# Shared FFN of an attention and mixture-of-experts layer: blocks in pairs on one Trainium2 core, and a new order of the slot

### What is the reference?

```python
# x: (8, 512, 256)
x = x + layernorm(attn(layernorm(x)))   # linear attention, chunks of 128, 16 heads
x = x + layernorm(ffn(layernorm(x)))

def ffn(h):                             # T = 4096 tokens, H = 256
    combined = ...                      # top 2 of 8 experts, INTER = 512
    shared = (silu(h @ w_gate) * (h @ w_up)) @ w_down    # 1024 columns wide
    return combined + shared
```

### Which lines change?

Two blocks of the hidden layer are taken at a time. Piece 0, 2, 4, 6 is now the gates of two blocks, in bank FB0, and piece 1, 3, 5, 7 the ups of the same two, in FB1; before, a piece was gate and up of one block, and pieces took the banks in turn. ACT's Silu, DVE's multiply, ACT's copy to the high half and DVE's subtraction for the low half each work on 512 columns, once a pair, where they worked on 256, once a block. FB0 is free after the Silu, FB1 after the multiply. The matmuls of a piece are 12 of 256 columns, as before. `ODD` and `EVEN` are unchanged. The scratch tile of the squares now shares the memory of oT, and `sg` has twice the columns.

In the slot, each engine's work stands in another order. TensorE: odd place 4 goes ahead of the state update, values of groups 1 to 3 and the second projection are placed anew, and even place 3 and odd place 2 stand before the first values. ACT and DVE: the FFN steps stand at other places among the attention and norm steps; DVE's second norm (x1) now stands ahead of the rotation of q and k, and its statistics right behind the rotation, ahead of the state update; DVE's read of the logits stands ahead of the scaling of q. ACT's Tanh for the gate stands last in the slot, and its look-ahead step xs later than before. POOL: the power for the layer norms and the decay of k stand ahead of the stores of routing entries.

```diff
@@ -203,8 +203,8 @@
         logits_ready, topped, top_found = sem("logits_ready"), sem("topped"), sem("top_found")
         x1_out, rows_out = sem("x1_out"), sem("rows_out")
         shared_out = sem("shared_out")
-        piece_ready, piece_act, piece_free, act_hi, act_lo = (sem("piece_ready"), sem("piece_act"),
-            sem("piece_free"), sem("act_hi"), sem("act_lo"))
+        piece_ready, act_hi, act_lo = sem("piece_ready"), sem("act_hi"), sem("act_lo")
+        piece_free = [sem("gate_free"), sem("up_free")]
...
@@ -256,8 +256,8 @@
         sd = fb("sd", [P, 2, 4, C])
         state = fb("state", [P, KT, P])
         oT = fb("oT", [P, KT, C])
+        sq = oT[:, :, :].rearrange("p k t -> p (k t)")
         y = fb("y", [P, D])
-        sq = fb("sq", [P, D])
         upd = fb("upd", [P, KT, P])
         nT = fb("nT", [P, 2, KT, C], F16)
...
-        sg = fb("sg", [P, 2, 2 * C])
+        sg = fb("sg", [P, 2, 4 * C])
         aT = fb("aT", [P, 2, SHARED // P, 2 * C], F16)
...
-                sp.wait_ge(piece_free, unit * PIECES + 9 + i)
+                sp.wait_ge(piece_free[i], unit * 5 + 5)
                 sp.dma_start(shared_d[bass.ds(unit * 2 * C + i * C, C), :], ysh[:, :]).then_inc(shared_out, 16)
...
@@ -573,22 +573,22 @@
             def piece(unit, parity, p):
                 if p == "split":
                     return
-                n = unit * PIECES + p
-                bank = FB[p % 2]
-                if not (isinstance(n, int) and n < 2):
-                    pe.wait_ge(piece_free, n - 1)
+                bank, used = FB[p % 2], unit * 5 + p // 2
+                if not (isinstance(used, int) and used < 1):
+                    pe.wait_ge(piece_free[p % 2], used)
                 if p < 8:
                     if p == 0:
                         pe.wait_ge(rowsT_lo, unit * 2 + 2)
                         if isinstance(unit, int) and unit == 0:
                             pe.wait_ge(set_lo, SET_SPLIT[2])
                     for half in range(2):
-                        cols = slice(half * SHARED + p * P, half * SHARED + (p + 1) * P)
+                        first_col = p % 2 * SHARED + (p // 2 * 2 + half) * P
+                        cols = slice(first_col, first_col + P)
                         last = product(bank[:, half * 2 * C:(half + 1) * 2 * C],
                                        [([wGU[:, a, k, cols] for a in range(2)], [rT[:, parity, a, k, :] for a in range(2)])
                                         for k in range(KT)])
                 else:
-                    pe.wait_ge(act_lo, unit * 8 + 8)
+                    pe.wait_ge(act_lo, unit * 4 + 4)
                     tok = slice((p - 8) * C, (p - 7) * C)
                     last = product(bank[:, 0:D], [([aT[:, a, j, tok] for a in range(2)], [wDn[:, a, j, :] for a in range(2)])
                                                   for j in range(SHARED // P)])
@@ -686,6 +686,8 @@
                     for k in range(KT):
                         last = nc.tensor.transpose(A5[:, k * P:(k + 1) * P], oT[:, k, :], ident)
                     last.then_inc(o_ready, 1)
+                odd(0)
+                even(0)
                 if "attend" in on and c == 2:
                     pe.wait_ge(decayed, 4 * t)
                     pe.wait_ge(stage_sum, 3 * b + 3)
...
@@ -768,18 +767,30 @@
                                              start=k == 0, stop=False, skip_group_check=True)
+                if isinstance(t, int) and t == CHUNKS + 1:
+                    pe.wait_ge(ranked, 2 * LAST + 3)
+                    rank(SEQS)
+                even(3)
+                odd(2)
+                if "attend" in on:
                     values(0)
                     scores_free(2)
                     scores_free(3)
                     scores(2)
-                    values(1)
                 if "norm" in on:
                     pe.wait_ge(nT_lo, tt + 1)
                     if isinstance(tt, int) and tt == 0:
                         pe.wait_ge(set_lo, SET_SPLIT[1])
                     product(A5[:, 0:D], [([nT[:, a, k, :] for a in range(2)], [wO[:, a, k, :] for a in range(2)])
                                          for k in range(KT)]).then_inc(attn_ready, 1)
+                if "attend" in on:
+                    values(1)
                 odd(3)
+                if "project" in on:
+                    if "attend" in on:
+                        pe.wait_ge(kT_copied, t + 1)
+                    projection(1, A2)
+                odd(4)
                 if "attend" in on:
...
@@ -890,23 +894,26 @@
 
             xs_rows(0, 0)
 
+            def pair(p):
+                return slice(2 * p, 2 * p + 2)
+
             def piece_hi(unit, p):
-                if p == "split" or 1 <= p < 8:
-                    p = 8 if p == "split" else p
-                    act.wait_ge(piece_free, unit * PIECES + p)
-                    nc.scalar.activation(aT[:, 0, p - 1, :], sg[:, (p - 1) % 2, :], ACT.Copy).then_inc(act_hi, 1)
+                if p == "split" or p in (2, 4, 6):
+                    q = 3 if p == "split" else p // 2 - 1
+                    act.wait_ge(piece_free[1], unit * 5 + q + 1)
+                    nc.scalar.activation(aT[:, 0, pair(q), :].rearrange("p j t -> p (j t)"), sg[:, q % 2, :], ACT.Copy).then_inc(act_hi, 1)
 
             def piece(unit, p):
-                if p == "split":
+                if p == "split" or p in (1, 3, 5, 7):
                     return
                 act.wait_ge(piece_ready, unit * PIECES + p + 1)
                 if p < 8:
-                    if not (isinstance(unit, int) and unit * 8 + p < 2):
-                        act.wait_ge(act_lo, unit * 8 + p - 1)
-                    nc.scalar.activation(sg[:, p % 2, :], FB[p % 2][:, 0:2 * C], ACT.Silu, scale=s(C_F)).then_inc(piece_act, 1)
+                    if not (isinstance(unit, int) and unit * 4 + p // 2 < 2):
+                        act.wait_ge(act_lo, unit * 4 + p // 2 - 1)
+                    nc.scalar.activation(sg[:, p // 2 % 2, :], FB0[:, :], ACT.Silu, scale=s(C_F)).then_inc(piece_free[0], 1)
                 else:
                     act.wait_ge(shared_out, (unit * 2 + p - 7) * 16)
-                    nc.scalar.activation(ysh[:, :], FB[p % 2][:, 0:D], ACT.Copy, scale=s(C_FD)).then_inc(piece_free, 1)
+                    nc.scalar.activation(ysh[:, :], FB[p % 2][:, 0:D], ACT.Copy, scale=s(C_FD)).then_inc(piece_free[p % 2], 1)
 
             def rows_hi(j, i):
...
@@ -1178,19 +1187,23 @@
             chain(nc.vector.tensor_tensor(sc[:, T0_:T0_ + 1], pw[:, 0:1], pw[:, 0:1], ALU.mult))
             times((C_A, pw[:, 0:1], 2.0 ** -24), (C_AH, pw[:, 0:1], 2.0 ** -25), (S_Q, rp[:, 0:1], 2.0 ** 5), (C_S, s(T0_), 2.0 ** -10))
 
-            def lo(unit, p):
-                dve.wait_ge(act_hi, unit * 8 + p + 1)
-                nc.vector.tensor_tensor(aT[:, 1, p, :], sg[:, p % 2, :], aT[:, 0, p, :], ALU.subtract).then_inc(act_lo, 1)
+            def lo(unit, q):
+                dve.wait_ge(act_hi, unit * 4 + q + 1)
+                at_q = slice(2 * q, 2 * q + 2)
+                nc.vector.tensor_tensor(aT[:, 1, at_q, :].rearrange("p j t -> p (j t)"), sg[:, q % 2, :],
+                                        aT[:, 0, at_q, :].rearrange("p j t -> p (j t)"), ALU.subtract).then_inc(act_lo, 1)
 
             def piece_lo(unit, p):
-                if p == "split" or 1 <= p < 8:
-                    lo(unit, 7 if p == "split" else p - 1)
+                if p == "split" or p in (2, 4, 6):
+                    lo(unit, 3 if p == "split" else p // 2 - 1)
 
             def piece(unit, p):
-                if p != "split" and p < 8:
-                    dve.wait_ge(piece_act, unit * 8 + p + 1)
-                    nc.vector.scalar_tensor_tensor(sg[:, p % 2, :], FB[p % 2][:, 2 * C:], s(C_FU), sg[:, p % 2, :],
-                                                   ALU.mult, ALU.mult).then_inc(piece_free, 1)
+                if p in (1, 3, 5, 7):
+                    q = p // 2
+                    dve.wait_ge(piece_ready, unit * PIECES + p + 1)
+                    dve.wait_ge(piece_free[0], unit * 5 + q + 1)
+                    nc.vector.scalar_tensor_tensor(sg[:, q % 2, :], FB1[:, :], s(C_FU), sg[:, q % 2, :],
+                                                   ALU.mult, ALU.mult).then_inc(piece_free[1], 1)
 
             def choose(rb, last_chunk):
```

More of the change, by code:

```diff
@@ L720, in slot @@
                     stack(1, A2).then_inc(kstack_T, 1)
+                if isinstance(t, int) and t == 0:
+                    pe.wait_ge(set_sum, 1)
+                    spread(FB0[:, 0:P], pmax[:, 1:2]).then_inc(set_all, 1)
+                if "attend" in on:
                     stack(0, A1)
@@ L811, in slot @@
                     last.then_inc(set_all, 1)
-                odd(5)
+                if isinstance(t, int) and t == CHUNKS:
+                    pe.wait_ge(decayed, 4 * CHUNKS)
+                    rank(LAST)
+                if "attend" in on:
+                    values(2)
```

(149 more changed lines are left out.)

171 lines of the change are left out of this document (36 added, 135 removed).

### What does the profiler show before the change?

The page is one execution under the profiler, slowest core; times in us unless marked ns, Lnnn a source line. Parts: engine busy times, 40 slices in busy tenths (PEclk is TensorE's granted clock), DMA queues, the critical chain, the costliest instruction groups (busy, mean ns, idle before and its releaser), DMA issues. The chain is left out here.

```text
span 1002.0 us, 27637 instructions
## 1 busy us (share of the span) xinstructions
PE 888.5 (89%) x7892; PEld 634.5 (63%) x7893; DVE 668.1 (67%) x1876; ACT 559.0 (56%) x1123; POOL 582.6 (58%) x580
## 2 busy tenths in 40 slices
PE   3676999999999999999999977899999999999910
PEld 1344777767767767777777756566666666666610
DVE  4678889898888888888988875344444444444445
ACT  3656767667667667666676633344444444444424
POOL 2344656757667676577677653355555555555447
PEclk9777999999999999999999989999999999999965
DMA  8112213222213222233132211563434343434374
GB/s 311 49 38 65 80 59 93 84 72 92 80 53 85 78 68 74 68 79 94 42 100 77 68 39 28 141 138 57 61 55 61 55 63 53 60 55 60 41 191 165
DMA packets 84532, 80.97 MB, mean 81 GB/s; under 512 B 29168, under 2 KB 77440, under 8 KB 84320
## 3 DMA queue, kind: packets, MB, share of 16 engines
q1 hardware_dynamic: 68768, 61.56, 21.1%
q0 software_dynamic: 15712, 18.76, 11.8%
HBM read 54.06 MB, written 27.30 MB: 81 GB/s over the span
## 5 line engine op out<-in xcount | busy, mean ns | idle before, releaser
L541 PE MATMUL bank<-w1s,eT 128*128 x852 | 195.5, 379 | 3.5 <-DVE eT L1525 3.5
L541 PE MATMUL bank<-rT,wF 128*128 128x256 f16 x1536 | 186.2, 274 | 2.0 <-DVE sg L1192 1.8
L1704 POOL DMA_INDIRECT shared_d<-res,sidx x71 | 112.9, 1590 | 120.2 <-DMA shared_d<-res,sidx 105.3
L1544 DVE SCALAR_TENSOR_TENSOR eg<-bank,exp_scale,eg 128x512 f32<-128x512 f32 x71 | 53.3, 751 | 168.4 <-PE bank L541 164.8
L541 PEld LDWEIGHTS bank<-rT,wF 128*128 128x128 f16 x1536 | 144.7, 98 | 26.7 <-DVE sg L1192 4.9
L541 PEld LDWEIGHTS bank<-w1s,eT 128*128 128x128 f16 x852 | 83.2, 98 | 89.4 <-issue 4.2
L541 PE MATMUL bank<-w2s,eaT 128*128 x852 | 104.7, 273 | 0.5 <-issue 0.5
L541 PE MATMUL bank<-wA,xT 128*128 128x512 f16 x384 | 99.6, 399 | 4.9 <-DVE wA L1168 4.9
L1277 DVE SCALAR_TENSOR_TENSOR sd<-bank,sc,c 128x512 f32<-128x512 f32 x128 | 91.3, 745 | 17.5 <-PE bank L639 17.3
L1623 POOL TENSOR_TENSOR rcs<-qk,c 128x1024 f32<-128x1024 f32 x32 | 75.6, 2362 | 42.2 <-ACT qk L1004 42.1
L541 PE MATMUL bank<-wF,aT 128*128 128x256 f16 x768 | 93.2, 281 | 7.4 <-DVE aT L1183 6.4
(11 more groups left out here) (201 smaller groups left out, 1680.6 us busy)
## 6 DMA issues: line engine op xcount, KB each, us to landing
stage<-in_L_ffn_w SPq DMA_DIRECT2D x48, 512.0 KB, 3.7
xin<-in_L_attn_x SPq DMA_DIRECT2D x32, 128.0 KB, 2.9
res_d<-x SPq DMA_DIRECT2D x32, 128.0 KB, 2.2
rows_d<-rows SPq DMA_DIRECT2D x32, 128.0 KB, 1.8
shared_d<-ysh SPq DMA_DIRECT2D x32, 128.0 KB, 2.3
cx<-res_d SPq DMA_DIRECT2D x8, 512.0 KB, 4.4
cs<-shared_d SPq DMA_DIRECT2D x8, 512.0 KB, 6.0
out<-cs SPq DMA_DIRECT2D x8, 512.0 KB, 2.9
```

What stands on the lines that cost most here:

```text
L541: last = nc.tensor.matmul(bank, left, right, start=i == 0, stop=i == len(steps) - 1)
L1544: nc.vector.scalar_tensor_tensor(eg[:, i % 2, :], (A1, A3)[i % 2][:, :], exp_scale[:, bass.ds(e, 1), 2:3].rearrange("p a b -> p (a b)"), e ...
L1704: nc.gpsimd.indirect_dma_start(out=shared_d[:, :], in_=res[k][:, :], in_offset=None, out_offset=bass.IndirectOffsetOnAxis(ap=sidx[k][:, 0: ...
```

### How long did it take before?

| | |
|---|---|
| median of 3 runs | 1002.97 us (1000.88 to 1003.39) |
| the profiled execution | 1004.12 us, its span 1002.0 us |
| TensorE busy | 888.5 us (89%) |
| DVE busy | 668.1 us (67%) |
| ACT busy | 559.0 us (56%) |
| POOL busy | 582.6 us (58%) |

### What was expected?

The prediction took TensorE to pace the long middle, capping the gain there at about 12 us. It summed 5 us from the middle and 2 us from the ends: 1003 - 7 = 996 us, range 984 to 1010.

### Did it help?

Change in run time: -0.47%.

The kernel took 997.98 us (median of 5, 996.74 to 999.54) and the kernel before, measured beside it, 1001.27 us (median of 5, 1000.88 to 1003.39). The ratio on record is 0.9953, with a 95% interval of 0.9939 to 0.9966: about 4.7 us faster. The two medians as they stand are 3.3 us apart, so the size of the gain is known to between 3 and 5 us only; that it is a gain is clear, as every execution of the one kernel was shorter than every one of the other. The profiled execution took 999.02 us, its span is 997.1 us, and TensorE's matmuls were busy 888.1 us of it, about as before (888.5).

The account below looks back on a forecast made before the run.

Parts of the forecast that it names:

- Saved work on ACT and DVE: Shared FFN steps over 64 pairs: 512-column instructions save fixed cost, about 28 us of ACT and 23 us of DVE.
- two guesses: Shared FFN, per pair: ACT's copy to the high half saves perhaps 0.2 us, DVE's subtraction perhaps 0.15 us.
- How much of it reaches TensorE: Whole kernel: nearly all saved ACT and DVE work is off the path; about 7 us in sum is won.
- the FFN waits that it named: TensorE's weight loads waiting on FFN steps: 4.9 us for the multiply and 5.6 us for the subtraction lie on the path.
- The cap in the middle: From 100 to 560 us TensorE is busy 448.09 of 460 us, so at most about 12 us can be won.
- The term that missed: Middle, 100 to 560 us: 5 us of TensorE's 12 us of idle time are won.
- The term of the ends: Ends of the kernel: 2 us of idle time won; two drain slices stand at 5.86 and 5.10 us idle.
- The rival: Rearranged slot: one misplaced step makes TensorE wait 0.6 us in 32 slots, costing 19 us, 1015 us; chance of slower 0.30.

### Why was the prediction right in direction, and where its sum was off?

The prediction was 996 us from about 1003, 7 us faster, with 984 to 1010 as range. The ratio of 0.9953 is 4.7 us, and the medians, 1001.27 and 997.98 us, are 3.3 us apart. **The main cause of the gain is that ACT and DVE take the shared FFN's blocks 512 columns at a time.** With that alone, every step left at its old place, the kernel took 0.9969 (0.9955 to 0.9983) of the time before, 3.1 us less. With every step at its new place but each of the four FFN steps issued as two instructions of 256 columns, it took 1.0009 (0.9997 to 1.0022): no gain is left. That kernel keeps the banks, the buffers and the hand-over once a pair, so these and the new order gave no gain without the longer instructions. What the order adds on top of the pairs, 1.6 us by the ratios, lies within their intervals.

- *Saved work on ACT and DVE.* The prediction put it at 28 and 23 us, from rows of 256 and 512 columns and two guesses (its own terms for ACT, 255 ns and 0.2 us a pair, make 29). The durations agree: ACT's two steps fell from 113.0 us to 84.2, DVE's two from 113.8 to 91.6, which is 28.8 and 22.2 us. But durations overstate what an engine gets back, as the end of one instruction's record overlaps the start of the next by about 0.1 us. By the pages ACT's whole busy time fell from 559.0 us to 540.8 and DVE's from 668.1 to 656.7, by 18.2 and 11.4 us, and with the pairs at the old places by 20.8 and 14.5. So this step was right in durations and half to three quarters of that in time.
- *How much of it reaches TensorE.* The prediction said that nearly all is off the path, and forecast 7 us in all. 4.7 us did, of about 30 us of busy time saved. Right. The way is another than the FFN waits that it named, though. DVE was busy 301.44 of 347.41 us in twenty steady slots and works in order, so what TensorE takes from it can come earlier once its FFN steps are shorter. With the pairs alone, TensorE's idle time in these slots fell from 9.97 us to 6.58: ahead of the transposes of the second norm's rows from 3.0 to 0.7, of the transposes of y from 1.3 to none, of the scores from 3.3 to 2.3 and of the output projection from 1.5 to 0.8. The wait for the subtraction of the FFN itself did not shrink but grew, from 0.7 to 2.7 us. In the whole change the weight loads also wait less, from 60 to 620 us, for the rows (18.4 to 10.6), for the split of the normed rows (7.3 to 3.6) and for the multiply (4.9 to none), but that is mostly the order's work: with the pairs alone these waits were 15.7, 6.0 and 4.2 us, and with the new order and steps of 256 columns 9.1, 3.0 and 0.5, in a kernel that was no faster than the one before. The wait for the subtraction shrank only with both, from 5.6 us to 3.4, and was 7.6 with the pairs alone and 5.1 with the order and 256 columns.
- *The cap in the middle, about 12 us of idle TensorE.* In the twenty slots it idled 9.97 us before and 10.17 after. With the copy and the subtraction of the shared FFN cut to 16 of 512 columns, which took another 18 us off DVE and 16 off ACT there, these slots went from 346.27 us to 339.11, with 4.97 us idle left. That is 8.3 us less than before the change and stays under the cap, but it caps the middle alone: the same kernel won another 3.5 us in the start and 6.2 in the drain, 15 us in all. The waits behind the cap are waits for DVE, so TensorE's matmuls bound what could be won, while DVE decided how much was. The matmuls are the same in number, yet their busy time fell from 336.10 to 334.14 us, so part of what counts as busy is most likely waiting. The Trainium skill, page "Perfetto Trace Analysis", section "Identifying the Most-Contended Engine", says that matmul busy time is a bad measure of the distance to the roofline, because the instructions are pipelined; this trace agrees to the extent of those 2 us.
- *The term that missed: 5 us won in the middle.* It was 1.1 us over the twenty slots. They are three quarters of the stretch that the prediction meant (346 of 460 us), so some 3.8 of the 5 us belong to them, and less than a third of that came. The pairs would have given 3.65 us there (347.41 to 343.76), and the new order took 2.5 us back (346.27). The prediction saw the reordering as a risk of a new wait in every slot, and as the other side of its range, but not as a loss inside a net gain. It is one: TensorE now stands 2.6 us before the values and 1.2 us before the scores for DVE's decayed scores, where with the old order it stood 0.0 for them before the values.
- *The term of the ends, 2 us.* In the two traces it was 3.8 us: 2.05 to the start of the ninth slot, 1.32 from the 29th slot to the first expert matmul (the drain), 0.39 behind the expert tiles. In the start the gain is the wait for the rows of the second norm in the fifth slot, 6.9 us before and 4.5 after. With the new order on ACT, DVE and POOL but not on TensorE it was 4.9 us; with the new order on TensorE alone, or with none, it stayed 6.9. Set against the pairs alone, the new order won 1.7 us in the start and 1.8 in the drain and lost 2.5 in the middle. Which moved step wins the drain was not tried, and a difference of that size in the drain can also come from the granted clock, which is below 1.00 there. That the sum of the two terms came near is in part luck: one was too large and the other too small.
- *The rival, an order that makes TensorE wait 0.6 us in each slot, 1015 us.* It did not come true for the change, but the mechanism is real and its price was set rather low. With pairs and the new order on ACT, DVE and POOL alone the kernel took 1018.8 us, in the twenty slots 0.9 us a slot more than the pairs at the old places; with it on TensorE alone, 1042.0 us and 1.4 us a slot. With single blocks at places close to the new ones it took 1115.2 us. No part of the new order that was tried by itself did as well as none of it.

Something else bears on the halves. The Trainium skill, page "Perfetto Trace Analysis", section "Optimizing Scalar/DVE Operations", advises larger operations where the engine is saturated, and breaking them up where Scalar or Vector are not saturated but cause bubbles on others. Here DVE was 87% busy in the middle and TensorE idled for it, and the larger operation won: 0.9953 against 1.0009. The two halves were handed over together, so whether an earlier hand-over of the first half helps was not tried.

### What carries over to other kernels?

Work taken off an engine that is not the bottleneck can still help when it works in order, is nearly full (DVE at 87% here) and feeds the bottleneck; read what can be won from the bottleneck's idle time in that stretch, and treat start, middle and drain apart, each with its own cap. Take what an engine gets back from its busy time and not from the durations of its instructions, which overlap. Merge steps before moving them, and measure the merge with the old order too: here it gave 3.1 us of the 4.7, and in the steady slots it did better without the new order. An order of four in-order engines is one object; changing TensorE's stream alone to the better kernel's order cost 4%, where the whole set could not be told from the old one for certain (0.9953 and 0.9969).

### What did the runs show of the hardware?

For these shapes one instruction of 512 columns costs about as much as one of 256 and half another. DVE's multiply from a bank took 478 ns and 746, its subtraction 422 and 684, ACT's Silu from a bank 471 and 685, its copy from SBUF 412 and 631. Issued back to back on halves, each instruction lasts as long as alone (the two Silus 471 and 473 ns, the two multiplies 480 and 475), but the second starts before the first has ended. On average over the 53 pairs from 100 to 560 us, both halves together took 0.84 us for the Silu, 0.72 for the copy, 0.87 for the multiply and 0.76 for the subtraction. So a split into two cost 0.08 to 0.15 us, and not the 0.16 to 0.26 that the difference of the durations suggests. And a matmul group's busy time need not be pure work: the same 3592 matmuls of twenty slots counted 336.10 us busy in one kernel and 334.14 in another, at a granted clock of 1.00 in both.
